# The first edge stage of a graph network: second layer one step later on TensorE, exponentials for eight steps at once, 232 steps in place of 233

### Which function is being tuned?

```python
logits = leaky_relu(concat(xn[col], xn[row]) @ w_att + b_att)
attn   = masked_softmax(logits, mask)            # over all edges of one direction
h = attn * concat(xn[col], edge_attr)            # 128 + 64 features
h = relu(layernorm(h @ w1 + b1) * g1 + be1)      # 192 -> 256
h = relu(layernorm(h @ w2 + b2) * g2 + be2)      # 256 -> 128
flow = segment_sum(where(mask, h, 0), row)       # 6250 nodes x 128
```

### What does the change do?

Four things are changed: TensorE's second layer and all that follows it get a lag one larger (and `compare` too, as the one-hot matrices are needed a step later); the exponents, exponentials and variance floors are made for eight steps at once in place of four; a wait of `relu1` for `v2_in_psum` is left out; and the rounding of `GROUPS` gives 928 groups and 232 steps in place of 932 and 233.

```diff
-GROUPS = -(-((E + BINS * (P - 1)) // P + STEP - 1) // STEP) * STEP
+GROUPS = -(-((E + BINS * (P - 1)) // P) // STEP) * STEP
...
+        SPAN = 2 * LOT
+        assert WINDOW % SPAN == 0 and STEPS % SPAN == 0
...
-        turns, floors = sb("turns", [P, 2, LOT, T]), sb("floors", [P, 2, LOT, T])
+        turns, floors = sb("turns", [P, 2, SPAN, T]), sb("floors", [P, 2, SPAN, T])
...
@@ SyncE, load_lot
-                        engine.wait_ge(floors_ready, s.turn(LOT, LOT, LOT - WINDOW))
+                        engine.wait_ge(floors_ready, s.turn(SPAN, SPAN, SPAN - WINDOW))
...
@@ GpSimd
-            pipeline(pool, STEPS, WINDOW, [(0, gather), (7, compare)])
+            pipeline(pool, STEPS, WINDOW, [(0, gather), (8, compare)])
...
@@ TensorE, turn_ea
-                engine.wait_ge(scales_ready, s.turn(LOT, LOT, LOT))
+                engine.wait_ge(scales_ready, s.turn(SPAN, SPAN, SPAN))
...
-            pipeline(pe, STEPS, WINDOW, [(4, turn_ea), (8, second_product), (10, node_sum), (7, turn_v),
+            pipeline(pe, STEPS, WINDOW, [(4, turn_ea), (9, second_product), (11, node_sum), (7, turn_v),
                                          (4, first_product)])
...
@@ ScalarE
-            def scale_lot(s):
+            def scale_span(s):
-                if s.slot(LOT) == 0:
+                if s.slot(SPAN) == 0:
                     r = s.slot(WINDOW)
-                    engine.wait_ge(turned_lot, s.turn(LOT, LOT, LOT))
-                    A.activation(rec[:, r:r + LOT, :, R_L].rearrange("p s t -> p (s t)"),
+                    engine.wait_ge(turned_span, s.turn(SPAN, SPAN, SPAN))
+                    A.activation(rec[:, r:r + SPAN, :, R_L].rearrange("p s t -> p (s t)"),
...
@@ relu1
                 engine.wait_ge(v_turned, s.n(1, 1))
-                if s.trip is not None or s.at >= 2:
-                    engine.wait_ge(v2_in_psum, s.n(1, -1))
...
-            pipeline(act, STEPS, WINDOW, [(4, scale_lot), (8, relu1), (9, squares2), (9, deviation2), (4, copy_ea),
+            pipeline(act, STEPS, WINDOW, [(4, scale_span), (8, relu1), (10, squares2), (10, deviation2), (4, copy_ea),
                                           (5, squares1), (6, deviation1)])
...
@@ VectorE, turn_span (floor_span likewise over eight steps)
                     engine.wait_ge(rec_in[r // LOT], s.turn(WINDOW, 16, 16))
-                    if s.trip is not None or s.at >= 2 * LOT:
-                        engine.wait_ge(scales_ready, s.turn(LOT, LOT, -LOT))
+                    engine.wait_ge(rec_in[r // LOT + 1], s.turn(WINDOW, 16, 16))
+                    if s.trip is not None or s.at >= 2 * SPAN:
+                        engine.wait_ge(scales_ready, s.turn(SPAN, SPAN, -SPAN))
...
-            pipeline(dve, STEPS, WINDOW, [(10, invert2), (3, turn_lot), (10, norm2), (6, variance1), (5, floor_lot),
-                                          (11, add0), (10, shift2), (11, add1), (5, join), (11, add2), (7, invert1),
-                                          (7, compare), (11, add3), (10, relu2), (7, norm1)])
+            pipeline(dve, STEPS, WINDOW, [(11, invert2), (3, turn_span), (11, norm2), (6, variance1), (5, floor_span),
+                                          (12, add0), (11, shift2), (12, add1), (5, join), (12, add2), (7, invert1),
+                                          (8, compare), (12, add3), (11, relu2), (7, norm1)])
```

More of the change, by code:

```diff
@@ L1001, in phase_first_edges @@
         p_sum = ps("p_sum")
-        offset, turned_lot, scales_ready, floors_ready = sem("e_offset"), sem("e_turned_lot"), sem("e_scales_ready"), sem("e_floors_ready")
+        offset, turned_span, scales_ready, floors_ready = sem("e_offset"), sem("e_turned_span"), sem("e_scales_ready"), sem("e_floors_ready")
         onehot_ready, compared = sem("e_onehot_ready"), sem("e_compared")
@@ L1137, in _ @@
             A = nc.scalar
-            def scale_lot(s):
-                if s.slot(LOT) == 0:
+            def scale_span(s):
+                if s.slot(SPAN) == 0:
                     r = s.slot(WINDOW)
-                    engine.wait_ge(turned_lot, s.turn(LOT, LOT, LOT))
-                    A.activation(rec[:, r:r + LOT, :, R_L].rearrange("p s t -> p (s t)"),
-                                 turns[:, s.slot(2 * LOT) // LOT, :, :].rearrange("p s t -> p (s t)"), ACT.Exp)\
-                        .then_inc(scales_ready, LOT)
+                    engine.wait_ge(turned_span, s.turn(SPAN, SPAN, SPAN))
+                    A.activation(rec[:, r:r + SPAN, :, R_L].rearrange("p s t -> p (s t)"),
+                                 turns[:, s.slot(2 * SPAN) // SPAN, :, :].rearrange("p s t -> p (s t)"), ACT.Exp)\
+                        .then_inc(scales_ready, SPAN)
             def copy_ea(s):
@@ L1205, in _, with turn_span @@
             rows = w["rows"][:, :, :].rearrange("p i f -> p (i f)")
-            def turn_lot(s):
-                if s.slot(LOT) == 0:
-                    r, b = s.slot(WINDOW), s.slot(2 * LOT) // LOT
+            def turn_span(s):
+                if s.slot(SPAN) == 0:
+                    r, b = s.slot(WINDOW), s.slot(2 * SPAN) // SPAN
                     engine.wait_ge(rec_in[r // LOT], s.turn(WINDOW, 16, 16))
-                    if s.trip is not None or s.at >= 2 * LOT:
-                        engine.wait_ge(scales_ready, s.turn(LOT, LOT, -LOT))
[L1214 to L1217, removed]
@@ L1219, in floor_lot @@
-            def floor_lot(s):
-                if s.slot(LOT) == 0:
+                    engine.wait_ge(rec_in[r // LOT + 1], s.turn(WINDOW, 16, 16))
+                    if s.trip is not None or s.at >= 2 * SPAN:
+                        engine.wait_ge(scales_ready, s.turn(SPAN, SPAN, -SPAN))
+                    V.tensor_tensor(turns[:, b, :, :], shift[:, bass.ds(s.n(T), SPAN * T)].rearrange("p (s t) -> p s t", t=T),
+                                    rec[:, r:r + SPAN, :, R_L], ALU.subtract).then_inc(offset, SPAN)
@@ L1222, in floor_lot, with floor_span @@
+                    engine.wait_ge(offset, s.turn(SPAN, SPAN, SPAN))
+                    V.tensor_scalar(turns[:, b, :, :], turns[:, b, :, :], R_MOST, None, ALU.min).then_inc(turned_span, SPAN)
+            def floor_span(s):
+                if s.slot(SPAN) == 0:
                     r = s.slot(WINDOW)
[L1223 to L1226, removed]
+                    engine.wait_ge(scales_ready, s.turn(SPAN, SPAN, SPAN))
+                    V.scalar_tensor_tensor(out=floors[:, s.slot(2 * SPAN) // SPAN, :, :], in0=rec[:, r:r + SPAN, :, R_L],
+                                           scalar=LN_EPS, in1=rec[:, r:r + SPAN, :, R_L], op0=ALU.mult, op1=ALU.mult)\
+                        .then_inc(floors_ready, SPAN)
@@ L1239, in variance1 @@
                 engine.wait_ge(sq1_done, s.n(T, T))
-                engine.wait_ge(floors_ready, s.turn(LOT, LOT, LOT))
-                V.scalar_tensor_tensor(out=var[:, h, :], in0=sq[:, h, 0, :], scalar=1.0 / H, in1=floors[:, s.slot(2 * LOT) // LOT, s.slot(LOT), :],
+                engine.wait_ge(floors_ready, s.turn(SPAN, SPAN, SPAN))
+                V.scalar_tensor_tensor(out=var[:, h, :], in0=sq[:, h, 0, :], scalar=1.0 / H, in1=floors[:, s.slot(2 * SPAN) // SPAN, s.slot(SPAN), :],
                                        op0=ALU.mult, op1=ALU.add).then_inc(var1_ready, 1)
```

### What did one profiled run look like?

The page is one execution under the profiler, slowest core; times in us unless marked ns, Lnnn a source line. Parts: engine busy times, 40 slices in busy tenths (PEclk is TensorE's granted clock), DMA queues, the critical chain, the costliest instruction groups (busy, mean ns, idle before and its releaser), DMA issues. The chain is left out here.

```text
span 6813.4 us, 115730 instructions
## 1 busy us (share of the span) xinstructions
PE 4582.3 (67%) x23637; PEld 3065.5 (45%) x23638; DVE 4315.9 (63%) x9695; ACT 2790.6 (41%) x11262; POOL 3891.1 (57%) x3928
## 2 busy tenths in 40 slices
PE   1444444443787777777787886765666565999998
PEld 1233323332676666666676754222222222455444
DVE  5555555555666666666666745665666665888888
ACT  2111111111565555556555633221222211877877
POOL 2555555555665555555555513655565554877877
PEclk9666666666798888888888955888888888989988
DMA  7222222222222222222222402322332226000000
GB/s 276 74 86 86 80 80 85 86 77 65 90 80 69 73 69 73 69 71 73 70 70 72 64 26 67 90 80 79 83 84 81 81 78 69 4 5 4 5 4 5
DMA packets 273623, 474.45 MB, mean 70 GB/s; under 512 B 94855, under 2 KB 177978, under 8 KB 273098
## 3 DMA queue, kind: packets, MB, share of 16 engines
q0 software_dynamic: 116224, 244.56, 14.1%
q1 hardware_dynamic: 144742, 188.90, 9.4%
q10 hardware_dynamic: 12132, 35.42, 1.3%
HBM read 375.78 MB, written 92.87 MB: 69 GB/s over the span
## 5 line engine op out<-in xcount | busy, mean ns | idle before, releaser
L1050 POOL DMA_INDIRECT e_u<-u_table,e_rec x932 | 948.8, 1018 | 918.2 <-DVE e_v L1234 680.6
L1650 PE MATMUL m_p_q<-m_q,m_onehot 128*128 128x512 f32 x1864 | 981.5, 680 | 590.4 <-DVE m_onehot L1674 436.4
L1618 POOL DMA_INDIRECT m_q<-x_table,m_rec x932 | 918.3, 985 | 635.9 <-issue 264.2
L700 POOL DMA_INDIRECT records<-b_stage,b_islot x832 | 823.9, 990 | 799.7 <-DVE b_islot L881 565.1
L1694 DVE TENSOR_TENSOR mix_sum<-mix_sum,m_p_q 128x512 f32 x932 | 638.0, 685 | 489.0 <-issue 250.9
L1650 PEld LDWEIGHTS m_p_q<-m_q,m_onehot 128*128 128x128 f32 x1864 | 390.7, 219 | 1180.5 <-issue 1146.7
L1634 ACT ACTIVATE m_q<-m_q,m_rec 128x160 f32<-128x160 f32 x932 | 322.5, 416 | 1243.6 <-DMA m_q<-x_table,m_rec 1112.6
L774 PE MATMUL b_p_all<-b_terms,b_onehot 128*128 128x49 bf16 x4992 | 317.9, 207 | 718.0 <-issue 646.4
L1968 ACT ACTIVATE f_prod<-f_p_u,f_agg 128x64 f32<-128x64 f32 x3136 | 683.4, 380 | 163.9 <-PE f_p_u L1879 148.8
L1192 ACT ACTIVATE e_h_t<-e_p_turn,gb 128x512 f32<-128x512 f32 x466 | 337.1, 773 | 778.2 <-remote 403.7
L845 DVE TENSOR_TENSOR b_sel<-b_p_all,b_masks 128x784 f32<-128x784 f32 x208 | 202.8, 975 | 703.4 <-remote 683.0
(11 more groups left out here) (297 smaller groups left out, 9826.7 us busy)
## 6 DMA issues: line engine op xcount, KB each, us to landing
b_line_b<-edge_lines SPq DMA_DIRECT2D x52, 1024.0 KB
records<-b_pad_rec ACTq DMA_DIRECT2D x1, 33984.0 KB, 92.5
e_rec<-records SPq DMA_DIRECT2D x59, 576.0 KB
m_rec<-records SPq DMA_DIRECT2D x59, 576.0 KB
b_features<-in_edge_attr_dram SPq DMA_DIRECT2D x207, 128.0 KB
e_u<-u_table,e_rec POOLq DMA_INDIRECT x932
m_q<-x_table,m_rec POOLq DMA_INDIRECT x932
records<-b_stage,b_islot POOLq DMA_INDIRECT x832
```

What stands on the lines that cost most here:

```text
L700: nc.gpsimd.indirect_dma_start(dram["rec"], bass.IndirectOffsetOnAxis(ap=islot[0:rows, r, j:j + 1], axis=0), stage[0:rows, r, j, :], None) ...
L1050: nc.gpsimd.indirect_dma_start(u[:, r, j, :], None, dram["u"], bass.IndirectOffsetOnAxis(ap=index[:, q, j, R_COL:R_COL + 1], axis=0)).then ...
L1618: nc.gpsimd.indirect_dma_start(q[:, r, j, 0:QROW], None, dram["x1"], bass.IndirectOffsetOnAxis(ap=index[:, g, j, R_COL:R_COL + 1], axis=0))\
L1650: nc.tensor.matmul(p_q[s.slot(SUMS) * T + j][:, :], onehot[:, s.slot(SUMS), j, :], q[:, r, j, Q_X:QEND], start=True, stop=True).then_inc(s ...
```

### What were the times without the change?

| | us |
|---|---|
| median of three runs | 6750.06 |
| profiled execution, its own time | 6815.12 |
| its span | 6813.4 |
| sorting (0 to 1711) | 1711 |
| first edge stage (1711 to 3952) | 2241 |
| first node stage (3952 to 4199) | 247 |
| second edge stage (4199 to 5765) | 1566 |
| second node stage (5765 to 6813) | 1048 |

### What was predicted before the run?

A ring of waits was taken to bound the first edge stage. Stage -198, extra body +7, second edge stage -7 and clearing -1 give -199 us; off the 6750 us median, rounded, 6550 us, range 6440 to 6700.

### Did it help?

Faster: a run takes 3.5% less time than it did.

The changed kernel takes 6520.54 us (median of 4 runs, 6512.02 to 6544.73) against 6758.6 us (4 runs, 6743.65 to 6773.5) before on the same chip: 238 us less, ratio 0.9654 with a 95% interval of 0.9618 to 0.969. Forecast were 6550 us and a range of 6440 to 6700. The profiled execution took 6512.02 us by its own time; its span is 6510.3 us.

What follows compares the result with a forecast made beforehand.

Steps and rivals of the forecast that it cites:

- The ring: First edge stage: late transposes delay `relu1`, `second_product` and the next `join`, alternating 8.39 and 10.89 us bodies; later second layer ends it.
- The body, 8.39 us: First edge stage's loop: every ordinary `join`-to-`join` interval becomes the short kind already measured, 2.04 + 4.98 + 1.37 us.
- The loop's ends, 6.5 us each: First edge stage, 11 loop turns: TensorE's unexplained idling before L1075 still adds 6.5 us each, 72 in all.
- The bodies written out, -25: Some 50 bodies outside the first edge stage's loop: half counted as 1 us shorter, -25 us.
- Exponentials: ScalarE, eight steps at once: 30 pairs of table loads go, 77 us; costed at nothing, range 0 to 77.
- two-lot wait: `turn_span` needs its second lot's records four bodies earlier; 12 us left, load lands within 4.4 us: costs nothing.
- The rule of the Trainium skill: ScalarE table switch: 1283 ns load plus 1380 ns drain; 60 on the path would bring 160 us more, forecast 6390.
- seen only after the last gather: First edge stage: TensorE completions falling into GpSimd's gathers reach `relu1` 1.22 us and `join` 1.37 us after the last.
- More than that: Rival, chance 0.09: first edge stage's completions no longer held, bodies 7.51 to 8 us, total 6460 to 6350 us.
- The slower one: Rival, chance 0.06: `node_sum` also held until the gathers end, delaying `add0`; body 9.94 us, total 6910 us.
- Only in part: Rival, chance 0.20: TensorE's slow clock or a new wait lengthens some bodies, mean 8.8 us, total 6645 us.
- no gain: Rival, chance 0.05: the wait moves to TensorE for `relu2` or VectorE for `deviation2`; body 9.1 us, total 6735.

Runs made afterwards that it cites:

- e1_lags: Kernel before with only the new lags on all four engines, 233 steps, exponentials for four steps and `relu1`'s wait kept: 6615.35 us, ratio 0.967.
- e2_spans: Changed kernel with the old lags and the old wait of `relu1`: 6852.09 us, ratio 1.0013.
- the control: The changed kernel itself, run again as the measure for the other experiments: 6578.42 us, ratio 0.964 to the kernel before.
- e6_lots: Changed kernel with exponentials made for four steps at once again: 6602.32 us, ratio 0.9648 to the kernel before.
- e5_relu_wait: Changed kernel with `relu1`'s wait for `v2_in_psum` put back: 6617.79 us, ratio 0.968 to the kernel before.
- e7_steps: Kernel before with 232 steps in place of 233 in both edge stages, nothing else: 6816.31 us, ratio 0.9962.
- e4_late: Changed kernel with GpSimd's gathers waiting for `first_product` instead of `join`: 6537.0 us, ratio 0.9548 to the kernel before.
- e11_order: Changed kernel with one one-hot matrix between gathers two and three, `node_sum` last on TensorE, `invert1` and `norm1` right behind `join`: 7016.22 us, ratio 1.0249.
- e3_split: Changed kernel with GpSimd making one of its two one-hot matrices between the second and third gather: 6433.8 us, ratio 0.9388 to the kernel before.
- e8_before_split: Kernel before with GpSimd making one of its two one-hot matrices between the second and third gather: 6503.21 us, ratio 0.9508.

### Why the prediction came out, point by point

**The ring and the second layer: right.** e1_lags and e2_spans show it from both sides. TensorE's wait before `second_product` is nearly gone, its 16 matmuls take 2.05 us in most bodies, the clock is 0.96 and nothing alternates.

**The body, 8.39 us: too long by 0.22.** The step that failed is that the early bodies of the kernel before would go on unchanged. They had two things late, `add0` (idle until 3092.46) and, 1.37 us after the last gather, `join` behind it. `add0` was late because `node_sum` was held there already: its update is recorded at 3092.12, 2.26 us after its end, and 138 of 226 in that trace are more than 0.3 us late. In the changed kernel it is 13 of 215: here `node_sum` ends at 2912.76 and `add0` runs at 2914.65 without having waited for it; `join` waits for `first_product` alone and starts 1.17 us after the last gather. The loop's median is 8.18 us, that of all 231 bodies 8.17: 231 x 0.22 = 51 us of the stage. On the control's chip the same kernel has 8.30, so part of this number is the chip's.

**The loop's ends, 6.5 us each: too much.** The `join`s of VectorE around one of them:

```profile
2856.16 1.23 DVE L1235 TENSOR_TENSOR e_v<-e_p_v,e_u 128x1024 f32<-128x1024 f32 x1 [1.24 <-PE e_p_v L1088]
2866.18 1.23 DVE L1235 TENSOR_TENSOR e_v<-e_p_v,e_u 128x1024 f32<-128x1024 f32 x1 [0.39 <-issue]
2876.05 1.23 DVE L1235 TENSOR_TENSOR e_v<-e_p_v,e_u 128x1024 f32<-128x1024 f32 x1
```

Two bodies take 19.89 us, 3.5 over 2 x 8.17; all eleven together 43 us in place of the 72 I took. TensorE is idle for nothing the profile shows before `turn_ea` 11 times (30.0 us) and not 22: of each turn's two stops one now falls beside other work.

**The bodies written out, -25: right.** The 31 ahead of the loop take 235.9 us and the 13 behind it 94.2, which is 29 less than at 8.17. Other bodies in the loop took 10 us more. 51 + 29 + 4 - 10 = 74, which is the stage's 1985 less 1911.

**Exponentials, two-lot wait, `relu1`'s wait, 232 steps: small, as costed.** By e6_lots the exponentials are worth 5 us of stage, within 0 to 77, and by e5_relu_wait that wait is worth 1. There are 57 table loads in the stage for 117 before. By e7_steps a step is worth some 8 to 44 us of the whole kernel's time, with 15 to 17 forecast for that run; the clearing's 1 us can't be told from the rest. The rule of the Trainium skill that I weighed (ScalarE: Activation LUTs, What ACT_TABLE_LOAD costs) would have brought, as an estimate from its figures, 160 us. The traces agree with it on the load's 1.28 us and show no drain behind it: the next activation starts 1.29 or 1.30 us after the load began, every time. The loads lie for the most part beside other work here.

**What would show it.** Two things did not come as written. The body is 8.18 us in the loop, just under 8.2 to 8.5. And `relu1` starts 1 us or more after the last gather in only 31 of the 185 bodies of the loop that I counted; on the median it starts 0.89 us before the last gather's end. (Of the two in the rows above, one starts 1.12 us after it, the other 0.26.) The transposes' updates are still late, 1.3 us on the median, but most come while the gathers run. So "seen only after the last gather" holds for `first_product` in this kernel and not for the transposes; it didn't change the sum, since `relu1` had a body's time.

**The rivals.** "More than that" wanted completions that aren't held. It was a real way to 7.44 us, but a pause in the gathers leads there and not TensorE's phase. The slower one did not come in the changed kernel, because `node_sum` ends 2.05 us into the gathers and mostly passes; e4_late moved it to 4.35 us, and it was held. In the kernel before it was held in part of the bodies at 2.05 us too, so that distance alone doesn't decide. "Only in part" and "no gain" wanted the slow clock or a new wait; the clock is 0.96 and the mean body 8.28 us (1911.8 / 231), where the first of the two had 8.8, although TensorE does have a new wait before `node_sum`.

Added up, forecast -199 in the trace, measured -303: 74 of the difference is the stage, and about 30 lies in stages whose code the change hardly touches. Against the medians it is -238. The forecast thus lies nearer to the measured time (6550 against 6520.54) than to the two traces; that is luck in part, since the profiled execution of the kernel before was 57 us above its median and that of the changed kernel 9 us below.

### What carries over to other kernels?

When a consumer sees its semaphore a microsecond or more after the producer's end, look at what the other engines issue at that time, and whether the delay ends with it: here the cure was a different order on GpSimd, an engine that took no part in the wait, and it gained more than the pipelining that hid the wait's consequence. Ahead of moving one stage in a list, write down for each wait in the list what stands behind it: e11_order, with `node_sum` behind `first_product`, is 9% slower than e3_split, and in its trace an addition ahead of `join` waits for that sum. And judge terms of a few microseconds by the stage's own time in the trace, not by the ratio of the whole.

### What did the runs show of the hardware that was not expected?

- A completion of TensorE that falls into the later part of GpSimd's run of four indirect gathers is recorded, and reaches ScalarE and VectorE, late. In the control 168 of 218 recorded updates of the transposes are more than 1 us late, 2.82 on the median, and `first_product`'s are 0.84 us late. With a pause of 0.83 us after the second gather the median of both is 0.01 us. That the run causes it is shown (e3_split, e8_before_split); how the two are coupled is not.
- VectorE's updates at the same time are not late where they can be matched one to one: 48 of `norm2` and `shift2` in the control's loop fall 2.3 to 5.0 us into a run of gathers, and none is more than 0.3 us late; of the transposes' 170 there, 161 are.
- In the changed kernel on the first chip most of the late updates of the transposes (114 of 154 in the loop) come before the last gather ends; in the control, on another chip, 42 of 165. What decides is open.
- The second node stage, the same code in all fourteen profiles, takes 1050 to 1139 us from the last gather on. Its last 1000 us in e7_steps (columns as in the first fence of this part of the document):

```profile
5784.10:6784.10 1000.00, 903.80 (x3563) 491.05 (x3562) 879.34 (x686) 797.39 (x3573) 791.45 (x531) 0.92 0.02 5
```

and in e5_relu_wait:

```profile
5653.00:6653.00 1000.00, 900.88 (x3241) 496.63 (x3240) 801.30 (x629) 724.41 (x3229) 716.72 (x483) 0.83 0.01 4
```

TensorE is as busy in both, but gets through 9% fewer matmuls at a granted clock of 0.83 than at 0.92. Why the clock differs there is open; it makes tens of microseconds, more than the prediction's terms for the second edge stage and the clearing together.
